# A GNN on one core: adding a group's own rows to the weighted neighbour rows in TensorE instead of VectorE

## The chip, the cores and the metric

One core of a Trainium2 chip runs the whole program. The metric is device microseconds from start to end; 0.5% is about 40 us.

## What is computed

100000 nodes of 128 channels and 50000 directed edges, sorted by their target. Two blocks follow each other, each on relu(layernorm(x)) and each added to x: three layers of a graph attention network (GAT), then three layers of a message-passing network. The change lies in the GAT layers.

```python
# one GAT layer; src and dst also hold one self loop per node
h = x @ W
s = h @ a_src
d = h @ a_dst
e = leaky_relu(s[src] + d[dst], 0.2)
w = exp(e - segment_max(e, dst)[dst])
alpha = w / (segment_sum(w, dst)[dst] + EPS)
out = segment_sum(alpha[:, None] * h[src], dst) + b
x = x + sigmoid(out)
```

Since the sum over a target's edges commutes with the product with W, the kernel sums alpha-weighted rows of x first and multiplies by W afterwards. The self loop of a node enters as the node's own row, weighted with its own share.

## The kernel before

A setup and a node pass come first (to about 2640 us): the node pass takes every node through all the layers as if it had no edges, while GpSimd (POOL) scatters and gathers lists of records. Then the edge slots get their rows (to 3080), the three calls of `gat_pass` follow (3082 to 5240), and three calls of `net_pass` end the program.

The 50000 edge slots, sorted by target, are cut into 98 groups of 512, four tiles of 128 (`U` = 4, `P` = 128). `gat_pass(l)` writes one straight program for each engine. The order on an engine is set by a list of pairs of a lag and a function: in step s the function runs for group s − lag, so every function runs once per group, in the order of the list (`flat`, line 903). Engines meet by semaphores. What matters here, for a group:

- POOL gathers the neighbours' rows `xs` by four indirect DMAs (line 1425, lag 1). SyncE (SP) loads indices, own rows `xo`, masks, and stores results; none of that is touched.
- VectorE (DVE) forms the dot products of `xs` with a vector (`source_dots`, line 1236, lag 5). Every seventh group it does the softmax's small operations for seven groups at once, on 28 partitions, alternating with small transposes by TensorE (PE): `logits`, `arguments`, `sum_carry`, `columns` and others, lags 6 to 9. They leave the two shares of each slot, of the neighbour and of itself, in `cols`.
- ScalarE (ACT) scales the neighbours' rows: `scale` (line 1538, lag 16) writes xw = share × xs.
- DVE adds the own rows: `add_self` (line 1245, lag 17), xw = own share × xo + xw, one instruction for each of the four tiles, since the share is a scalar of the partition.
- PE transposes the four tiles into a PSUM bank: `turn` (line 1492, lag 18). DVE sums along the edges of each target with a scan, `sum_edges` (line 1255, lag 19). PE multiplies by W and adds the bias: `multiply` (lines 1499, 1502, lag 20). ACT forms a tanh and half rows, DVE the new rows: `new_rows` (line 1269, lag 22), once per group.
- In layers 0 and 1 PE turns the new rows (`turn_back`, line 1519), ACT copies them, PE forms two dots per slot (`dot`, line 1525). In the last layer PE instead adds raw rows and own rows by identity products (`join_rows`, lines 1510 and 1512), and DVE has the statistics of the next layernorm on top.

The two functions that the change touches, with the waits that it moves (`ready` waits only where its last argument is positive; `landed` waits for a DMA):

Of the kernel before, what the change touches and what calls it, by code (L numbers as in the profile page):

```python
# [9 lines left out]
P = 128  # L10
U = 4
# [18 lines left out]
SG = 7  # L30
# [126 lines left out]
def build(nc, x, edges, edge_w, dst_rows, src_lookups, bnd_rows, bnd_cols, bnd_numbers, slot_numbers, node_numbers,  # L157
# [3 lines left out]
    ALU, ACT = mybir.AluOpType, mybir.ActivationFunctionType  # L161
    V, S, T, Q = nc.vector, nc.scalar, nc.tensor, nc.gpsimd
# [25 lines left out]
    with ExitStack() as ctx:  # L188
        def sb(name, shape, dt=f32, c=None):
            return (c or ctx).enter_context(nc.sbuf_tensor(name, shape, dt))  # L190
# [4 lines left out]
        def sem(name):  # L195
            in_phase.append(nc.alloc_semaphore(name=name))
            return in_phase[-1]
# [18 lines left out]
        banks = [ctx.enter_context(nc.psum_tensor(f"bank{k}", [P, U, P], f32)) for k in range(8)]  # L216
        flat_banks = [b[:, :, :].rearrange("p u e -> p (u e)") for b in banks]

        ident = sb("ident", [P, P])
# [690 lines left out]
        def ready(eng, sem, n):  # L910

            if n > 0:
                eng.wait_ge(sem, n)

        def of_ring(name, n, shape=(P, U, P), dt=f32, c=None):
            return [sb(f"{name}{k}", list(shape), dt, c) for k in range(n)]
# [4 lines left out]
        def landed(eng, sem, g, each=16):  # L921

            eng.wait_ge(sem[g % len(sem)], (g // len(sem) + 1) * each)
# [103 lines left out]
        def gat_pass(l, rows_before, gathered_before):  # L1027
# [3 lines left out]
            XR, OR = FIRST if l == 0 else 20, 9  # L1031
# [10 lines left out]
            sdot, scaled, selfed, turned, summed, product, tanh, half, new, joined, back, copied, dotted, dots_out = (  # L1042
                sem(f"g{l}_{k}") for k in ("source_dots", "scaled", "self_added", "turned", "summed", "product", "tanh", "half",
                                           "new_rows", "rows_joined", "turned_back", "copied", "dotted", "dots_copied"))
# [5 lines left out]
            with ExitStack() as c2:  # L1050
                gi = of_ring(f"g{l}_gi", 6, (P, U, MW), i32, c2)
                xs, xo = rows_before or of_ring(f"g{l}_xs", XR, c=c2), of_ring(f"g{l}_xo", OR, c=c2)
                gb = of_ring(f"g{l}_gb", 4, (P, U * P), c=c2)
                xw, acc = of_ring(f"g{l}_xw", 3, c=c2), of_ring(f"g{l}_acc", 3, (C, U * P), c=c2)
                th, xh, xn = of_ring(f"g{l}_th", 2, c=c2), of_ring(f"g{l}_xh", 3, c=c2), of_ring(f"g{l}_xn", XN, c=c2)
                xr = of_ring(f"g{l}_xr", 4, c=c2) if last_layer else None
                if last_layer:
                    hn = of_ring(f"g{l}_hn", 3, c=c2)
                    es = of_ring(f"g{l}_es", 2, (P, SG, U, NF), c=c2)
                    st = of_ring(f"g{l}_st", 2, (P, SG * U, 6), c=c2)  # L1060
                    ms = of_ring(f"g{l}_ms", 2, (P, 4, SG * U), c=c2)
# [11 lines left out]
                cols = of_ring(f"g{l}_cols", 2, (P, 2, ST), c=c2)  # L1073
# [8 lines left out]
                def column(g, k, u):  # L1082
                    return cols[g // SG % 2][:, k, g % SG * U + u:g % SG * U + u + 1]

                with nc.Block() as block:
                    @block.vector
                    def _(v):
# [4 lines left out]
                        def pre_seen():  # L1092
# [11 lines left out]
                                                   op0=ALU.mult, op1=ALU.max))  # L1104
# [134 lines left out]
                            last.then_inc(sdot, 1)  # L1239

                        def add_self(g):
                            v.wait_ge(scaled, g + 1)
                            landed(v, ol, g)
                            for u in range(U):
                                last = V.scalar_tensor_tensor(out=xw[g % 3][:, u, :], in0=xo[g % OR][:, u, :],
                                                              scalar=column(g, 1, u), in1=xw[g % 3][:, u, :],
                                                              op0=ALU.mult, op1=ALU.add)
                            last.then_inc(selfed, 1)

                        def sum_edges(g):  # L1250
                            v.wait_ge(turned, g + 1)
# [33 lines left out]
                        def scales(g):  # L1285
# [21 lines left out]
                            for k in range(NEWTON):  # L1307
# [9 lines left out]
                            marks["scales", s] = n_norm[0]  # L1317

                        flat(GE, [(6, logits), (7, arguments), (8, sum_carry), (9, columns), (5, source_dots), (17, add_self),
                                  (6, max_carry), (7, sums), (8, shares), (19, sum_edges), (22, new_rows)]  # L1320
                             + ([(22, stats), (22, scales)] if last_layer else []))
# [110 lines left out]
                    def _(pe):  # L1432
# [55 lines left out]
                        def turn(g):  # L1488
                            pe.wait_ge(selfed, g + 1)
                            ready(pe, summed, g - 1)  # L1490
                            for u in range(U):
                                last = T.transpose(banks[g % 2][:, u, :], xw[g % 3][:, u, :], ident[:, :])
                            last.then_inc(turned, 1)

                        def multiply(g):
# [26 lines left out]
                        def dot(g):  # L1522
                            pe.wait_ge(copied, g + 1)
                            ready(pe, dots_out, g)
                            T.matmul(flat_banks[5][0:2, :], lhsT=v_own[:, l + 1, :], rhs=nT[g % 2][:, :],
                                     start=True, stop=True).then_inc(dotted, 1)
                        flat(GE, [(6, max_to_row), (8, sums_to_column), (18, turn), (20, multiply)]
                             + [(5, dots_to_rows), (6, max_to_column), (7, sums_to_row), (8, to_columns)]
                             + ([(19, join_rows)] if last_layer else [(23, turn_back), (24, dot)]))
# [366 lines left out]
        with ExitStack() as c3:  # L1896
            first_rows = of_ring("g0_xs", FIRST, c=c3)
            first_gathered = [nc.alloc_semaphore(name=f"g0_gathered{k}") for k in range(FIRST)]
            edges_pass(first_rows, first_gathered)
            in_phase.extend(first_gathered)  # L1900
            gat_pass(0, first_rows, first_gathered)
        for l in range(1, LAYERS):
            gat_pass(l, [], [])
# [70 lines left out]
```

## Time and profile before

| | us |
|---|---|
| median of 3 runs | 8018.68 (8008.94 to 8047.11) |
| the profiled execution | 8033.12 |
| its span | 8031.3 |
| busy in the span: PE, DVE | 5535.7 (69%), 4449.5 (55%) |
| busy in the span: ACT, POOL | 3480.3 (43%), 4233.0 (53%) |

Busy shares over the whole span mix phases with different limits; what a GAT layer is worth has to be read in its own stretches. In rows of the trace, `x4` is a count of instructions, and the text after `<-` in brackets is what ended the idle time ahead. An fp32 matmul can stand as more than one instruction there. The names of releasers are inferred from semaphores whose numbers are used again from phase to phase, so that in the GAT layers a name that belongs to the setup (`p_rows<-in_x_dram,p_es`) stands for a signal of PE.

### The profile page before, as it was taken

The page shows a single profiled execution, that of the slowest core. Times are in us where ns is not written, and L with a number is a line of the kernel's source. Part 1 is how long each engine was busy: PE and PEld are TensorE (multiplying, and loading weights), DVE is VectorE, ACT ScalarE, POOL GpSimd, SP SyncE. Part 2 cuts the span into 40 slices and gives each one's busy share as a digit, 9 for nine tenths or more (in the row PEclk, how much of TensorE's full clock was granted, in tenths as well). Part 3 has the DMA queues.
Part 4 walks back from the last instruction along what each step waited for, and adds up shares of the span by engine and source line. Part 5 has one row for each costly group of instructions (what it writes and reads, how often), then busy time and mean ns, then how long its engine had stood idle before and what let it go on. Part 6 is the DMA issues. An engine that isn't in the chain of part 4 may idle for free. (4 is left out here: it accounts for less than half of the span.)

```text
span 8031.3 us, 106158 instructions
## 1 busy us (share of the span) xinstructions
PE 5535.7 (69%) x23702; PEld 3202.0 (40%) x23702; DVE 4449.5 (55%) x12357; ACT 3480.3 (43%) x7690; POOL 4233.0 (53%) x4317
## 2 busy tenths in 40 slices
PE   3555459999999255764667366768879996665655
PEld 2222226666666112332334133445545653332322
DVE  4323228888887168665667488834434443333333
ACT  2323228888887265543455255622222222222222
POOL 5777777781000410653664555246645654666656
PEclk8767669999999688777678687878889998888888
DMA  5334337877665354553555377645546664333332
GB/s 153 119 118 128 108 115 232 239 232 239 239 241 198 101 169 151 164 155 115 154 158 167 117 223 228 225 140 166 163 150 200 208 196 122 103 102 99 105 96 81
DMA packets 873060, 1288.64 MB, mean 160 GB/s; under 512 B 290838, under 2 KB 343799, under 8 KB 866139
## 3 DMA queue, kind: packets, MB, share of 16 engines
q1 hardware_dynamic: 729954, 1051.71, 40.0%
q0 software_dynamic: 142688, 232.29, 12.4%
q8 instruction: 148, 2.42, 0.1%
q14 instruction: 270, 2.21, 0.1%
HBM read 634.34 MB, written 654.88 MB: 161 GB/s over the span
## 5 line engine op out<-in xcount | busy, mean ns | idle before, releaser
L1425 POOL DMA_INDIRECT g_xs<-table,g_gi x1048 | 1069.1, 1020 | 1199.4 <-DMA g_gi<-lookups 456.3
L1719 POOL DMA_INDIRECT n_xs<-table,n_gi x1176 | 1194.2, 1016 | 920.0 <-DMA n_gi<-lookups 464.1
L1862 DVE TENSOR_TENSOR_SCAN n_dT<-n_km,n_dT,bank 128x512 f32<-128x512 uint8 x291 | 372.0, 1278 | 1567.9 <-PE bank L1747 587.2
L693 PE MATMUL bank<-n_xT,gat_w 128*128 128x512 f32 (+1 forms) x1176 | 646.2, 689 | 223.0 <-issue 198.3
L712 PE MATMUL bank<-n_zT,wn 128*128 128x512 f32 (+1 forms) x1176 | 612.0, 656 | 150.3 <-issue 142.5
L1730 POOL DMA_INDIRECT out_dram<-n_xn,n_eo x392 | 437.7, 1117 | 345.9 <-ACT n_xn L1844 226.1
L1021 POOL DMA_INDIRECT g_xs<-table,en_src_first x128 | 121.1, 946 | 884.6 <-DMA en_src_first<-in_src_lookups_dram 845.9
L1822 ACT ACTIVATE n_eT<-bank,edge_b 128x512 f32<-128x512 f32 x294 | 202.3, 688 | 849.4 <-PE bank L1764 519.0
L885 DVE COPY n_ro<-bank 128x512 f32<-128x512 f32 (+1 forms) x392 | 259.1, 687 | 487.1 <-remote 295.8
L872 DVE COPY n_ro<-bank 128x512 f32<-128x512 f32 x392 | 258.4, 683 | 407.3 <-remote 342.7
L661 POOL DMA_INDIRECT p_lk<-node_map,p_gi x392 | 398.2, 1016 | 123.7 <-issue 116.8
L1795 PE MATMUL bank<-n_dT,wn 128*128 128x512 f32 x196 | 159.0, 905 | 437.9 <-ACT n_yT L1839 371.0
L633 POOL DMA_INDIRECT node_map<-p_es x392 | 393.6, 1004 | 119.6 <-issue 117.4
L1815 ACT ACTIVATE n_sT<-bank 128x512 f32<-128x512 f32 x294 | 175.6, 597 | 640.6 <-DMA decays<-g_gm 399.7
L628 POOL DMA_INDIRECT p_rows<-in_x_dram,p_es x392 | 384.0, 980 | 124.7 <-issue 117.6
L693 PEld LDWEIGHTS bank<-n_xT,gat_w 128*128 128x128 f32 x1176 | 236.2, 218 | 479.3 <-issue 453.6
L1538 ACT ACTIVATE g_xw<-g_xs,g_cols 128x128 f32<-128x128 f32 x1176 | 371.1, 387 | 114.4 <-DVE g_cols L1227 82.7
L762 ACT ACTIVATE n_sg<-bank,gat_b 128x512 f32<-128x512 f32 (+1 forms) x588 | 366.4, 679 | 116.6 <-remote 84.7
L722 PE MATMUL bank<-ident,n_zT 128*128 128x128 f32 (+1 forms) x2352 | 330.8, 286 | 118.8 <-issue 92.9
L1502 PE MATMUL bank<-gat_w,g_acc 128*128 128x128 f32 x2352 | 401.1, 322 | 0.0
L773 ACT ACTIVATE n_zT<-bank,node_b 128x512 f32<-128x512 f32 (+1 forms) x588 | 364.3, 678 | 70.7 <-remote 39.4
L703 PE MATMUL bank<-ident,n_xT 128*128 128x128 f32 (+1 forms) x2352 | 323.2, 286 | 94.2 <-issue 93.3
(268 smaller groups left out, 13496.6 us busy)
## 6 DMA issues: line engine op xcount, KB each, us to landing
table<-n_ro SPq DMA_DIRECT2D x768, 256.0 KB
g_gb<-decays SPq DMA_DIRECT2D x294, 256.0 KB
n_xd<-table SPq DMA_DIRECT2D x294, 256.0 KB
table<-g_xn SPq DMA_DIRECT2D x196, 256.0 KB
g_xo<-table SPq DMA_DIRECT2D x196, 256.0 KB
edge_feats<-n_eT SPq DMA_DIRECT2D x196, 256.0 KB
table<-n_xn SPq DMA_DIRECT2D x196, 256.0 KB
n_ea<-edge_feats SPq DMA_DIRECT2D x196, 256.0 KB
```

Source lines behind the costliest of these rows:

```text
L628: q.indirect_dma_start(out=edge_rows[b][:, u, :], out_offset=None, in_=x, in_offset=bass.IndirectOffsetOnAxis(ap=es[b][:, u, DSTI:DSTI + 1 ...
L633: q.indirect_dma_start(out=node_map, out_offset=bass.IndirectOffsetOnAxis(ap=es[b][:, u, OUTL:OUTL + 1].bitcast(i32), axis=0), in_=es[b][: ...
L661: q.indirect_dma_start(out=lk[b][:, u, :], out_offset=None, in_=node_map, in_offset=bass.IndirectOffsetOnAxis(ap=gi[b][:, u:u + 1], axis=0 ...
L693: T.matmul(banks[2 + m][:, :, 0:p], lhsT=gat_w[:, m, :], rhs=xT[m][g][:, :, 0:p], start=True, stop=True).then_inc(d_mm[m], 1)
L712: T.matmul(banks[2 + m][:, :, 0:p], lhsT=wn[m][:, 0, :], rhs=zT[m][g][:, :, 0:p], start=True, stop=True).then_inc(c_mm[m], 1)
L762: S.activation(sg[m][g][:, :, 0:p], banks[2 + m][:, :, 0:p], ACT.Sigmoid, bias=gat_b[:, m:m + 1]).then_inc(d_sg[m], 1)
L1425: q.indirect_dma_start(out=xs[g % XR][:, u, :], out_offset=None, in_=tables[l], in_offset=bass.IndirectOffsetOnAxis(ap=gi[(g - G0) % 6][:, ...
L1502: last = T.matmul(to[:, u, :], lhsT=acc[g % 3][:, u * P:(u + 1) * P], rhs=gat_w[:, l, :], start=False, stop=True, skip_group_check=True)
L1538: last = S.activation(xw[g % 3][:, u, :], xs[g % XR][:, u, :], ACT.Copy, scale=column(g, 0, u))
L1719: q.indirect_dma_start(out=xs[g][:, u, :], out_offset=None, in_=tables[L], in_offset=bass.IndirectOffsetOnAxis(ap=gi[g][:, u, slot_word:sl ...
L1730: q.indirect_dma_start(out=out, out_offset=bass.IndirectOffsetOnAxis(ap=eo[g][:, u, OUTF:OUTF + 1].bitcast(i32), axis=0), in_=xn[g][:, u, ...
L1862: V.tensor_tensor_scan(in_order(dT[g][:, :]), kept(g), in_order(flat_banks[1]), 0.0 if begins(g) else carry(dT[g.before(1)]), ALU.mult, AL ...
```

## The change

`add_self` on DVE no longer adds: it writes own share × xo for all four tiles with one instruction, the shares read as a broadcast operand, into a new ring `xv` of two buffers. It waits for the own rows, as before, and for the turn of the group two before, which is the last reader of the buffer; it no longer waits for ACT's scaling. `turn` on PE transposes and adds in one: for each tile a matmul of xw with the identity opens a sum in PSUM, and one of xv with the identity closes it. It now waits for ACT's scaling itself.

```diff
+                xv = of_ring(f"g{l}_xv", 2, c=c2)
...
                         def add_self(g):
-                            v.wait_ge(scaled, g + 1)
                             landed(v, ol, g)
-                            for u in range(U):
-                                last = V.scalar_tensor_tensor(out=xw[g % 3][:, u, :], in0=xo[g % OR][:, u, :],
-                                                              scalar=column(g, 1, u), in1=xw[g % 3][:, u, :],
-                                                              op0=ALU.mult, op1=ALU.add)
-                            last.then_inc(selfed, 1)
+                            ready(v, turned, g - 1)
+                            i = g % SG * U
+                            V.tensor_tensor(xv[g % 2][:, :, :], xo[g % OR][:, :, :],
+                                            cols[g // SG % 2][:, 1, i:i + U].unsqueeze(2).broadcast_to([P, U, P]),
+                                            ALU.mult).then_inc(selfed, 1)
...
                         def turn(g):
                             pe.wait_ge(selfed, g + 1)
                             ready(pe, summed, g - 1)
+                            pe.wait_ge(scaled, g + 1)
                             for u in range(U):
-                                last = T.transpose(banks[g % 2][:, u, :], xw[g % 3][:, u, :], ident[:, :])
+                                T.matmul(banks[g % 2][:, u, :], lhsT=xw[g % 3][:, u, :], rhs=ident[:, :],
+                                         start=True, stop=False, skip_group_check=True)
+                                last = T.matmul(banks[g % 2][:, u, :], lhsT=xv[g % 2][:, u, :], rhs=ident[:, :],
+                                                start=False, stop=True, skip_group_check=True)
                             last.then_inc(turned, 1)
```

The lists of lags are unchanged, so nothing changes its place on any engine, and no DMA is added, moved or dropped. DVE in layer 1 before, in the step ahead of a softmax step and its beginning (numbers behind a name are those of ring buffers; `bank6` holds the softmax's transposes):

```order
L1245 SCALAR_TENSOR_TENSOR g1_xw2<-g1_xo8,g1_cols1,g1_xw2 128x128 x4
L1255 SCALAR_TENSOR_TENSOR g1_acc0<-g1_gb2,g1_acc2,bank0 128x512
L1269 SCALAR_TENSOR_TENSOR g1_xn3<-g1_th1,g1_xh0 128x512
L1138 TENSOR_TENSOR g1_t00<-bank6,g1_sc0 28x128
L1140 SCALAR_TENSOR_TENSOR g1_ee0<-g1_t00 28x128
```

The same place on DVE after (line numbers up to `add_self` are one further, from the scan on as before, and past the turn four further):

```order
L1246 TENSOR_TENSOR g1_xv0<-g1_xo8,g1_cols1 128x512
L1255 SCALAR_TENSOR_TENSOR g1_acc0<-g1_gb2,g1_acc2,bank0 128x512
L1269 SCALAR_TENSOR_TENSOR g1_xn3<-g1_th1,g1_xh0 128x512
L1139 TENSOR_TENSOR g1_t00<-bank6,g1_sc0 28x128
L1141 SCALAR_TENSOR_TENSOR g1_ee0<-g1_t00 28x128
```

Four instructions have become one; neighbours and places are the same. PE in layer 1 before, from one group's turn to the next and the first softmax transpose behind it (`brow` is the bias, `v_own` the vectors of the dots):

```order
L1492 MATMUL bank0<-ident,g1_xw0 128x128 x4
L1499 MATMUL bank2<-brow3_1,ones3 128x512
L1502 MATMUL bank2<-gat_w,g1_acc1 128x128 x4
L1519 MATMUL bank4<-ident,g1_xn1 128x128 x4
L1525 MATMUL bank5<-g1_nT0,v_own 2x512
L1492 MATMUL bank1<-ident,g1_xw1 128x128 x4
L1499 MATMUL bank3<-brow3_1,ones3 128x512
L1502 MATMUL bank3<-gat_w,g1_acc2 128x128 x4
L1447 MATMUL bank6<-ident,g1_zz0 28x128
```

The same place on PE after; of the first turn the fourth and last tile is shown, of the second the first:

```order
L1493 MATMUL bank0<-ident,g1_xw0 128x128
L1495 MATMUL bank0<-ident,g1_xv0 128x128
L1503 MATMUL bank2<-brow3_1,ones3 128x512
L1506 MATMUL bank2<-gat_w,g1_acc1 128x128 x4
L1523 MATMUL bank4<-ident,g1_xn1 128x128 x4
L1529 MATMUL bank5<-g1_nT0,v_own 2x512
L1493 MATMUL bank1<-ident,g1_xw1 128x128
L1495 MATMUL bank1<-ident,g1_xv1 128x128
```

A turn of four instructions of the program has become one of eight, two to each tile, in the same place between the small transposes and the products with W.

## Rows read from the trace of the kernel before

**Rows 1.** Busy us and instructions by engine, bodies and tails of the three layers.
```profile
core 0: us, PE busy (x) PEld busy (x) DVE busy (x) ACT busy (x) POOL busy (x), PEclk, DMA share, GB/s
3200.00:3600.00 400.00, 275.54 (x1210) 151.69 (x1210) 279.31 (x1022) 200.03 (x488) 239.07 (x236) 0.75 0.55 159
3625.00:3705.00 80.00, 73.43 (x400) 41.19 (x399) 69.23 (x181) 64.56 (x152) 0.00 (x0) 0.98 0.56 178
3900.00:4300.00 400.00, 258.77 (x1182) 140.46 (x1181) 270.85 (x982) 196.91 (x480) 248.87 (x240) 0.77 0.55 162
4360.00:4440.00 80.00, 73.39 (x395) 41.13 (x393) 67.96 (x179) 64.00 (x150) 0.00 (x0) 0.97 0.54 176
4600.00:5100.00 500.00, 342.25 (x1268) 192.57 (x1267) 411.41 (x1628) 260.02 (x686) 281.48 (x276) 0.79 0.71 220
5125.00:5226.00 101.00, 81.62 (x343) 46.68 (x341) 97.32 (x328) 72.71 (x192) 0.00 (x0) 0.91 0.68 233
```

**Rows 2.** The same view for line 1269 alone, three bodies; one instruction a group.
```profile
3200.00:3600.00 400.00, 39.47 (x60) 0.75 0.55 159
3900.00:4300.00 400.00, 38.86 (x59) 0.77 0.55 162
4600.00:5100.00 500.00, 44.93 (x68) 0.79 0.71 220
```

**Rows 3.** VectorE in order of time, a plain stretch of layer 1.
```profile
3948.24 0.67 DVE L1269 SCALAR_TENSOR_TENSOR g_xn<-g_th,g_xh 128x512 f32<-128x512 f32 x1
...
3949.67 1.15 DVE L1245 SCALAR_TENSOR_TENSOR g_xw<-g_xo,g_cols,g_xw 128x128 f32<-128x128 f32 x4
...
3951.93 0.66 DVE L1269 SCALAR_TENSOR_TENSOR g_xn<-g_th,g_xh 128x512 f32<-128x512 f32 x1
```

**Rows 4.** TensorE in order of time, the same stretch.
```profile
3948.39 0.60 PE L1519 MATMUL bank<-ident,g_xn 128*128 128x128 f32 x4
...
3949.87 0.66 PE L1492 MATMUL bank<-ident,g_xw 128*128 128x128 f32 x4
...
3950.78 1.16 PE L1502 MATMUL bank<-gat_w,g_acc 128*128 128x128 f32 x8
3951.77 0.60 PE L1519 MATMUL bank<-ident,g_xn 128*128 128x128 f32 x4
```

**Rows 5.** TensorE, then VectorE, in order of time around one stall.
```profile
3974.40 0.22 PE L1469 MATMUL bank<-ident,g_pr 28*1 28x28 f32 x1
...
3982.33 0.17 DVE L1193 COPY g_pc<-bank 1x28 f32<-1x28 f32 x1 [6.25 <-DMA p_rows<-in_x_dram,p_es]
```

**Rows 6.** Busy windows of the node pass, with POOL's transfers and without.
```profile
600.00:800.00 200.00, 119.59 (x334) 58.84 (x333) 63.88 (x166) 61.51 (x121) 158.25 (x174) 0.71 0.41 130
2000.00:2200.00 200.00, 199.74 (x1004) 129.32 (x1003) 177.31 (x490) 176.72 (x368) 0.00 (x0) 1.00 0.70 241
```

**Rows 7.** Groups of instructions by line: busy us, mean ns, idle before.
```profile
L1245 DVE SCALAR_TENSOR_TENSOR g_xw<-g_xo,g_cols,g_xw 128x128 f32<-128x128 f32 x1176 | 333.1, 339 | 71.2 <-ACT g_xw L1538 61.6 <-issue 7.9 <-DMA g_xo<-table 0.9
...
L1492 PE MATMUL bank<-ident,g_xw 128*128 128x128 f32 x1176 | 227.6, 325 | 70.2 <-DVE g_acc L1255 48.2 <-issue 11.8 <-DVE g_xw L1245 8.9
L1869 DVE TENSOR_TENSOR n_mT<-bank,n_eT 128x512 f32<-128x512 f32 x294 | 196.0, 667 | 20.6 <-ACT n_eT L1822 20.3
...
L1510 PE MATMUL bank<-g_xo,ident 128*128 128x512 f32 x196 | 136.1, 784 | 43.4 <-ACT g_xh L1547 31.9 <-issue 11.5
```

**Rows 8.** Windows of rows 1 for line 1492, the turn; TensorE busy, then weight loads.
```profile
3200.00:3600.00 400.00, 49.01 (x242) 31.70 (x243) 0.75 0.55 159
3625.00:3705.00 80.00, 11.67 (x72) 7.54 (x72) 0.98 0.56 178
3900.00:4300.00 400.00, 44.95 (x232) 29.26 (x232) 0.77 0.55 162
```

**Rows 9.** The same for line 1502, the products with W, bodies of layers 0 and 1.
```profile
3200.00:3600.00 400.00, 85.08 (x480) 71.89 (x480) 0.75 0.55 159
3900.00:4300.00 400.00, 77.55 (x472) 65.22 (x472) 0.77 0.55 162
```

## Prediction

> **What bounds the kernel now.** The change touches only the three GAT layers, so I cut the busy windows there. Each layer has two regimes. In its body GpSimd still gathers neighbour rows, and no engine is full: in layer 0, TensorE (PE) works 275.54 of 400 us, VectorE (DVE) 279.31, GpSimd (POOL) 239.07, at a granted clock of 0.75, a mix of TensorE's two levels of 2.4 and 1.2 GHz [rows 1]. Once the gathers are over a tail of about 80 to 100 us is left, POOL at 0: there PE works 73.43 of 80 us in layer 0 and 73.39 of 80 in layer 1, clock 0.97 to 0.98, while in layer 2 DVE is the full one, 97.32 of 101, beside PE's 81.62 [rows 1]. The body makes 60, 59 and 68 groups in its windows [rows 2], so 6.67, 6.78 and 7.35 us a group, about 80 groups a layer, 240 in all.
>
> The timeline shows what a body group is made of where nothing stalls. DVE goes from one "new rows" operation at 3948.24 to the next at 3951.93, 3.69 us without a gap: it sets that pace [rows 3]. PE goes from one transposing block to the next in 3951.77 − 3948.39 = 3.38 us, with little to spare [rows 4]. Every seven groups come the small softmax operations, in three heavier steps. And DVE stalls: in layer 1's body it is idle for 400 − 270.85 = 129 us, 0.32 of the time [rows 1]. In one such stall PE's last softmax transpose ends at 3974.40 + 0.22 = 3974.62, but DVE starts the operation that needs it only at 3982.33, after 6.25 us of idleness [rows 5]. The node pass has the same stamp: with POOL's indirect transfers running PE gets through 334 records in 200 us (0.60 us each), and with POOL still 1004 (0.20 each) [rows 6]. So three things share a seven-group round of 7 × 6.78 = 47.5 us: stalls, 0.32 × 47.5 = 15.2; four plain groups, 4 × 3.69 = 14.8; and three softmax steps with the remaining 17.5, 5.8 each.
>
> **The change part by part.** *DVE, out and in.* Four 128x128 scaled additions, 1.15 us as a block [rows 3], become one 128x512 product. The nearest rows are a DVE addition of two 128x512 tiles, 667 ns [rows 7], and the 128x512 scaled addition at 0.67 [rows 3]; I take 0.67, as the counts and shapes are the same; the bounds are the 0.34 of a quarter of its columns and the 1.15 of the block that it replaces, a change of ±0.4 us a group that matters only where DVE leads. So DVE gets 0.47 us a group back, 138 us over 294 groups if every one counted.
>
> The Trainium skill (VectorE: DVE Perf Modes, section on the TRN2 errata) says that each VectorE instruction on SBUF operands carries a fixed latency. By it one instruction in place of four saves three such latencies. The trace agrees: 339 ns for 128 columns [rows 7], but 0.67 us, and not 1.36, for 512 [rows 3].
>
> *DVE's waits.* The wait for ScalarE's scaling leaves DVE. It was worth at most 61.6 us in the whole program [rows 7], and ScalarE is late there because the same late PE signals hold it, so I take 0 (range −62 to 0). New is the wait for the turn two groups back, needed to reuse the second of two product buffers. The scan of that same group stands a little further on in DVE's same step and waits for the same turn, so the wait is only moved ahead, past the product and, in softmax steps, the carry and share operations: what could fill the time before it no longer does. In plain groups that is the product's 0.67 us at most, 240 × 0.67 = 161 in all, and only if DVE has nothing to spare once PE leads. I take 0. Behind the wait on DVE stand the scan and the new rows, and for the scan the product with W on PE.
>
> *PE, out and in.* Four transposes leave, eight plain fp32 matmuls of the same size come. A transpose shows as one record (1176 in 294 groups), an fp32 matmul as two (the identity product on 196 records for 98 groups) [rows 7]: 4 records become 16. Four transposes last 0.66 us and four fp32 matmuls, 8 records, 1.16 [rows 4], so 0.125 us per further record: 16 records take 1.16 + 8 × 0.125 = 2.16; two blocks back to back by their starts (0.99 from this block to the next) 1.98. I take 2.06: **+1.4 us a group at the full clock**. At the body's mix a turn costs 49.01 / 60.5 = 0.81 and 44.95 / 58 = 0.78 in layers 0 and 1 [rows 8], and eight matmul records 85.08 / 60 = 1.42 and 77.55 / 59 = 1.31 [rows 9]; twice the latter less the former is +2.0 and +1.85.
>
> *PE's new wait.* The turn itself now waits for ScalarE, which it did before by way of DVE: 0.
>
> *The tails.* 18 turns a layer fall into each (72 records of one to a transpose) [rows 8]. In layers 0 and 1 PE is 0.92 full, so 18 × 1.4 = 25 goes to the end, each. In layer 2 PE has 81.62 + 25.2 = 106.8, at 0.92 full 116 against 101: +15. DVE's saving counts for nothing there. Together **+65**.
>
> *The body.* A plain group goes from DVE's 3.69 to PE's 3.38 + 1.4 = 4.78, or +1.1; four of them +4.4 in a round. The three softmax steps have room (5.8 against 4.8) and may take DVE's saving, between 0 and −1.4; I take −0.4, since PE now stands close behind. So +4 a round, and 240 / 7 = 34 rounds: **+137**. Below, the body could absorb all (0); above, the whole added work at the mixed clock is 240 × 2.0 = 480.
>
> *The late signals.* If only the transfers decide how late PE's signals are, they add 0. If lateness counts PE's records, 1210 / 60 = 20 a group [rows 1, 2] become 32, and the stalls, 0.32 of 240 × 6.95 = 1668 us, or 534, grow by 12 / 20: +320. The transfers are unchanged, and the body already passes its records faster (400 / 1210 = 0.33 us) than the node pass does, so the number of records is not all of it. I take a quarter, **+80**.
>
> Sum: 8033 (the profiled execution's own time) + 65 + 137 + 80 = 8315. This execution stands 14 us above the median of 8018.68, so the forecast is **8301**.
>
> **The rivals.**
> *The body absorbs it* (chance 0.16). PE has 125 of 400 us free there, and at the full clock 60 × 1.4 = 84 fits. Against: at the clock of these windows PE would reach 275.54 + 60 × 2.0 = 396 of 400, and the free time lies in the stalls, not in the plain groups. Only the tails count: 8033 + 65 − 14 = 8084.
> *Lateness counts records* (0.20). For it the 334 records of the node pass, against it what was said above. 8033 + 65 + 137 + 320 − 14 = 8541.
> *PE's products are cheap and DVE's saving comes through* (0.08, the other side). Say eight products into an open sum last x longer than four transposes do. With x = 0 PE stays at 3.38 and leads DVE's 3.22: four plain groups gain 0.31 each, three softmax steps 0.47, layer 2's tail 18 × 0.47, so 34 × 2.65 + 8 = 98: 8033 − 98 − 14 = 7921. For it: DVE does set the plain groups [rows 3]. Against: two records for each identity product [rows 7], where this needs the time of half of one. It decides from x = 0.5 downwards.
> *Gain and loss cancel* (0.05). At x = 0.5, one record to each product, 8 in all: plain groups 3.88, +0.19 × 4 × 34 = +26; softmax steps −0.47 × 3 × 34 = −48; tails +0.5 × 36 − 8 = +10. That is 8033 − 12 − 14 = 8007. The same rows speak against it.
> *More passes than two* (0.05). With four passes a matmul the turn is 32 records, 4.0 us, or +3.3: plain groups 6.7, +3.0 × 4 × 34 = 408; softmax steps 6.7 against 5.8, 3 × 34 × 0.9 = 92; tails 54 × 3.3 = 178; lateness 80 × 28 / 12 = 187. That is 8033 + 865 − 14 = 8884. Against: two records, 0.125 us each, in every fp32 matmul shown.
> The Trainium skill (FP8 and Floating Point Precision, section TensorE Precision Notes) has true FP32 go through the array in 4 passes. The trace shows two records for each such matmul, and the measured block decides.
>
> **How the numbers follow.** The forecast holds 0.46, and its own range is 8190 to 8410: body +60 to +200, lateness 0 to +130. For 8 in 10 I reach down to 8080 (absorbed) and up to 8550 (lateness by records), leaving out what is faster and four passes. About 40 us, 0.5%, is what a measurement of this kernel can tell from no change. Faster 0.08; within it 0.05; slower 0.87: all the rest.
>
> **What the profile after would show.** Right: turn blocks of 16 records, about 2.05 us at full clock; the new product at 0.67 and once a group; in the tails 18 turns and PE still full, 25 us longer; in plain groups DVE waiting for PE with 4.8 us from one "new rows" to the next; DVE's idle share above 0.32. Wrong: plain groups still at 3.7 or less (the body absorbs, or DVE led), stalls in proportion to records (rounds of 60 us and more), or a granted clock in the body so much higher that PE's older work shrinks by as much as the turn grows. That last would also bring the forecast down towards 8084.

## The result: slower by 1.5%, less than half of what was forecast

The changed kernel took 8144.16 us (median of 9 runs, 8117.28 to 8175.39), the kernel before 8016.28 us on the same occasions (10 runs, 8004.52 to 8067.11): a ratio of 1.0147, 95% interval 1.0121 to 1.0172, about +118 us. The forecast was 8301, +282 on the 8018.68 known then. The direction was right, and the time lies inside the wide range of 8080 to 8550, but below the forecast's own 8190 to 8410, and the size was wrong by more than a factor of two.

The profiled execution took 8127.3 us with a span of 8125.6. What the rest of the program takes varies between executions by tens of us, so I compare the GAT section alone: from the first instruction of line 1269 (new rows) in layer 0 to the last in layer 2. It took 2088.7 us before (3136.3 to 5225.0) and 2197.2 after (3145.9 to 5343.1), +108.5. A further pair of profiles on another occasion gave 2088.2 and 2194.6, +106.4. I use +107.

Busy windows of the changed kernel, bodies and tails as in [rows 1] (window and its length; busy us and instructions of PE, of its weight loads, of DVE, ACT, POOL; granted clock, DMA share, GB/s):

```profile
3200.00:3600.00 400.00, 329.46 (x1850) 227.35 (x1850) 246.14 (x816) 193.55 (x473) 242.05 (x232) 0.87 0.54 155
3645.00:3725.00 80.00, 79.94 (x522) 56.75 (x523) 56.22 (x123) 54.84 (x131) 0.00 (x0) 1.00 0.54 162
3950.00:4350.00 400.00, 325.15 (x1864) 223.63 (x1864) 242.11 (x798) 191.91 (x466) 245.41 (x233) 0.88 0.55 158
4416.00:4496.00 80.00, 79.70 (x506) 57.41 (x507) 54.28 (x119) 53.64 (x129) 0.00 (x0) 0.96 0.52 153
4700.00:5200.00 500.00, 387.44 (x2009) 272.42 (x2008) 370.95 (x1386) 252.32 (x662) 270.85 (x263) 0.87 0.69 212
5236.00:5337.00 101.00, 96.79 (x544) 69.19 (x542) 86.93 (x264) 67.65 (x177) 0.00 (x0) 0.97 0.71 227
```

The same for line 1269 alone, the three bodies, to be read with [rows 2]:

```profile
3200.00:3600.00 400.00, 37.73 (x57) 0.87 0.54 155
...
3950.00:4350.00 400.00, 38.39 (x58) 0.88 0.55 158
...
4700.00:5200.00 500.00, 43.67 (x67) 0.87 0.69 212
```

57, 58 and 67 groups in place of 60, 59 and 68: the bodies slow down little (the forecast's +137 and +80, spread over 240 groups, would leave about 53, 52 and 61). In the tails of layers 0 and 1 PE is now full (79.94 and 79.70 of 80). PE in one tail group of the changed kernel, in order of time (start, us), to be read with [rows 4]:

```profile
4432.56 1.02 PE L1529 MATMUL bank<-g_nT,v_own 128*2 128x512 f32 x2
4433.51 0.49 PE L1493 MATMUL bank<-ident,g_xw 128*128 128x128 f32 x2
4433.84 0.39 PE L1495 MATMUL bank<-ident,g_xv 128*128 128x128 f32 x2
...
4435.18 0.39 PE L1495 MATMUL bank<-ident,g_xv 128*128 128x128 f32 x2
4435.50 0.38 PE L1503 MATMUL bank<-brow,ones 3*128 3x512 bf16 x1
...
4437.34 1.02 PE L1529 MATMUL bank<-g_nT,v_own 128*2 128x512 f32 x2
```

The turn of 16 records runs from 4433.51 to 4435.18 + 0.39 = 4435.57, 2.06 us, and PE comes round every 4437.34 − 4432.56 = 4.78 us: both as forecast. DVE in the same stretch and in the first plain groups of layer 1's body:

```profile
4432.70 0.67 DVE L1269 SCALAR_TENSOR_TENSOR g_xn<-g_th,g_xh 128x512 f32<-128x512 f32 x1
...
4435.67 0.69 DVE L1246 TENSOR_TENSOR g_xv<-g_xo,g_cols 128x512 f32<-128x512 f32 x1 [1.46 <-PE bank L1495]
...
4437.47 0.67 DVE L1269 SCALAR_TENSOR_TENSOR g_xn<-g_th,g_xh 128x512 f32<-128x512 f32 x1
```

```profile
3893.59 0.65 DVE L1269 SCALAR_TENSOR_TENSOR g_xn<-g_th,g_xh 128x512 f32<-128x512 f32 x1
...
3896.81 0.66 DVE L1269 SCALAR_TENSOR_TENSOR g_xn<-g_th,g_xh 128x512 f32<-128x512 f32 x1
...
3900.03 0.65 DVE L1269 SCALAR_TENSOR_TENSOR g_xn<-g_th,g_xh 128x512 f32<-128x512 f32 x1
```

In the tail DVE follows PE, 4.77 us a group, idle 1.46 us ahead of its product until the turn is done. But these plain groups of the body, the first of the layer, pass at 3.22 us, faster than before (3.69), though PE needs 4.78 for each. That is the row that contradicts the forecast. Over the whole body of layer 1 the four plain steps of a round have medians of 3.47, 3.23, 3.76 and 7.50 us, against 3.80, 3.69, 3.69 and 3.69 before: three stay near or below the old pace, and the last, just ahead of the softmax steps, waits.

### The profile page after: what moved, and what is told of

It is laid out like the page before. It is cut to its first block and busy times, and to the rows that moved or that the text cites. A ratio compares the mean times of both kernels' runs of the same rounds, so it can differ in the third digit from the quotient of the medians.

```text
span 8125.6 us, 112332 instructions
## 1 busy us (share of the span) xinstructions
PE 5855.0 (72%) x27230; PEld 3612.2 (44%) x27230; DVE 4321.6 (53%) x11475; ACT 3487.5 (43%) x7690; POOL 4231.3 (52%) x4317
## 5 line engine op out<-in xcount | busy, mean ns | idle before, releaser
L1493 PE MATMUL bank<-ident,g_xw 128*128 128x128 f32 x2352 | 523.9, 307 | 47.9 <-issue 35.8
L1495 PE MATMUL bank<-ident,g_xv 128*128 128x128 f32 x2352 | 497.4, 295 | 17.9 <-issue 17.2
L1493 PEld LDWEIGHTS bank<-ident,g_xw 128*128 128x128 f32 x2352 | 400.7, 211 | 215.2 <-issue 191.9
```

Of the source, the lines that this page charges most:

```text
L1493: T.matmul(banks[g % 2][:, u, :], lhsT=xw[g % 3][:, u, :], rhs=ident[:, :], start=True, stop=False, skip_group_check=True)
L1495: last = T.matmul(banks[g % 2][:, u, :], lhsT=xv[g % 2][:, u, :], rhs=ident[:, :], start=False, stop=True, skip_group_check=True)
```

## The experiments

Kernels of one set ran on the same chip, beside the kernel before; that one took 7792 and 7800 us in two of the sets and 8016 to 8056 in the others, so ratios are taken within a set. Theories at first: "absorbed" (TensorE's longer turn fills its own idle time in the body, and VectorE's saving is worth little) against "cancelled" (the turn costs what was forecast, and VectorE's saving gives it back).

**TensorE's half alone.** `half_ident` is 0.5 times the identity.

```diff
-    last = T.transpose(banks[g % 2][:, u, :], xw[g % 3][:, u, :], ident[:, :])
+    T.matmul(banks[g % 2][:, u, :], lhsT=xw[g % 3][:, u, :], rhs=half_ident[:, :], start=True, stop=False)
+    last = T.matmul(banks[g % 2][:, u, :], lhsT=xw[g % 3][:, u, :], rhs=half_ident[:, :], start=False, stop=True)
```

> VectorE as before (four scaled additions into xw); on TensorE only, each transpose becomes two fp32 matmuls of the same xw with half the identity, summed in PSUM: 16 records a turn, as in the changed kernel. Theory 'absorbed' (in the body the pace is set by late signals and the softmax round trips, TensorE's longer turn fills its own waiting time there, and VectorE's saving is worth little): about the time of the changed kernel, 8130 to 8170 us, tails longer by 20 us a layer. Theory 'cancelled' (the longer turn costs in the body about what was forecast, and VectorE's 0.47 us a group gives most of it back): 8016 + 118 + about 100 = 8235 us, with plain groups at 4.7 us or more in the body.

Measured: ratio 1.0176 (1.0141 to 1.0212), 7929.1 against 7792.25 us. That is near "absorbed" (1.4% to 1.9%), and below the 2.7% of "cancelled".

**VectorE's half alone**: the changed kernel with the old transposes of xw.

```diff
-    T.matmul(banks[g % 2][:, u, :], lhsT=xw[g % 3][:, u, :], rhs=ident[:, :], start=True, stop=False)
-    last = T.matmul(banks[g % 2][:, u, :], lhsT=xv[g % 2][:, u, :], rhs=ident[:, :], start=False, stop=True)
+    last = T.transpose(banks[g % 2][:, u, :], xw[g % 3][:, u, :], ident[:, :])
```

> TensorE as before (four transposes of xw a group), VectorE as in the changed kernel (one product into xv, with its waits). xv is not added, so the own rows are left out of the sum. Theory 'cancelled': VectorE's 0.47 us counts in nearly every body group and in layer 2's tail, so about 100 us faster than before, 7915 us. Theory 'absorbed': only layer 2's tail, where VectorE is full, and some softmax steps gain, 8 to 30 us: 7985 to 8010 us, within what can be told from no change.

Measured: 0.9934 (0.9896 to 0.9972), about −51 us: between the two theories, and above what "absorbed" allows. Its profiled execution, 20 us below its median, has a GAT section of 1994.1 us, 94 less than the kernel before in other sets and near "cancelled"; how large the gain is between these two stays open. Neither theory explains both halves.

**The same pair without gathers in layers 1 and 2.** POOL's indirect gathers are replaced by direct loads from SP:

```diff
+    def load_rows(g):   # SP, lag 1, only if l > 0; there POOL issues nothing
+        landed(sp, ix, g)
+        ready(sp, scaled, g - XR + 1)
+        for u in range(U):
+            sp.dma_start(xs[g % XR][:, u, :], group_rows(tables[l], g)[:, u, :]).then_inc(gx[g % XR], 16)
```

> The kernel before, with the indirect gathers of layers 1 and 2 replaced by direct DMAs of as many bytes from SyncE (the neighbours' rows are then the group's own rows, so another sum is computed); layer 0 keeps its gathers. If the late signals come with GpSimd's indirect transfers, the stalls go and a seven-group round takes about 14.8 + 17.5 = 32 us in place of 47.5: 2 us a group less over some 75 groups of each of two layers, 7700 to 7760 us. If the stalls belong to the softmax round trips or to SyncE's queue, layers 1 and 2 stay as they are: 7960 to 8060 us.

> The changed kernel with the same replacement in layers 1 and 2. With the stalls gone, the cover of the longer turn is gone: if a plain group then costs TensorE's 4.8 us in place of VectorE's 3.7, the change costs in layers 1 and 2 about 0.57 us a group or more, with tails and layer 0 some 150 us against the same kernel with the old turn. If the buffers between the engines let TensorE work the turns off during the softmax steps, it costs only tails and layer 0: 50 to 70 us.

Measured: 0.9521 (0.9480 to 0.9562) and 0.9561 (0.9520 to 0.9603) of the kernel before, 7421.02 and 7442.56 us against 7792.25. The stalls do belong to the indirect gathers: without them layers 1 and 2 fall from 734.1 and 786.1 us (each from the last new rows of the layer before to its own last) to 506.7 and 634.6. And with the cover gone the change costs less and not more: 543.6 and 624.5 us, +36.9 in layer 1 and −10.1 in layer 2. My 150 us were wrong, and the rounds show why. Line 1269 over one round of layer 1, old turn, then new turn:

```profile
3787.49 0.65 DVE L1269 SCALAR_TENSOR_TENSOR g_xn<-g_th,g_xh 128x512 f32<-128x512 f32 x1
...
3791.29 0.65 DVE L1269 SCALAR_TENSOR_TENSOR g_xn<-g_th,g_xh 128x512 f32<-128x512 f32 x1
...
3802.31 0.65 DVE L1269 SCALAR_TENSOR_TENSOR g_xn<-g_th,g_xh 128x512 f32<-128x512 f32 x1
...
3807.41 0.65 DVE L1269 SCALAR_TENSOR_TENSOR g_xn<-g_th,g_xh 128x512 f32<-128x512 f32 x1
...
3814.09 0.65 DVE L1269 SCALAR_TENSOR_TENSOR g_xn<-g_th,g_xh 128x512 f32<-128x512 f32 x1
...
3820.66 0.65 DVE L1269 SCALAR_TENSOR_TENSOR g_xn<-g_th,g_xh 128x512 f32<-128x512 f32 x1
```

```profile
3739.95 0.65 DVE L1269 SCALAR_TENSOR_TENSOR g_xn<-g_th,g_xh 128x512 f32<-128x512 f32 x1
...
3743.30 0.65 DVE L1269 SCALAR_TENSOR_TENSOR g_xn<-g_th,g_xh 128x512 f32<-128x512 f32 x1
...
3754.02 0.67 DVE L1269 SCALAR_TENSOR_TENSOR g_xn<-g_th,g_xh 128x512 f32<-128x512 f32 x1
...
3762.51 0.65 DVE L1269 SCALAR_TENSOR_TENSOR g_xn<-g_th,g_xh 128x512 f32<-128x512 f32 x1
...
3768.67 0.65 DVE L1269 SCALAR_TENSOR_TENSOR g_xn<-g_th,g_xh 128x512 f32<-128x512 f32 x1
...
3774.78 0.65 DVE L1269 SCALAR_TENSOR_TENSOR g_xn<-g_th,g_xh 128x512 f32<-128x512 f32 x1
```

With the new turn the four plain groups take 14.1 us in place of 14.8, and the first softmax step 8.5 in place of 5.1: there PE catches up. On the mean of ten rounds a round goes from 32.8 to 34.8 us. Layers 1 and 2 in these two kernels (windows of whole rounds, columns as above), old turn, then new:

```profile
3693.00:3955.50 262.50, 228.58 (x1128) 128.51 (x1127) 257.21 (x952) 187.22 (x455) 0.00 (x0) 0.88 0.78 229
4205.00:4506.00 301.00, 229.68 (x895) 131.61 (x896) 291.74 (x1165) 186.32 (x496) 0.00 (x0) 0.85 0.87 262
```

```profile
3638.50:3951.00 312.50, 311.96 (x2024) 219.98 (x2024) 262.91 (x883) 214.06 (x513) 0.00 (x0) 1.00 0.76 219
4186.00:4470.00 284.00, 259.20 (x1464) 185.86 (x1462) 267.02 (x1010) 185.75 (x485) 0.00 (x0) 0.97 0.88 269
```

DVE was full in both layers (257.21 of 262.5, 291.74 of 301). Now PE is full in layer 1 (311.96 of 312.5, nine rounds of 34.7), in softmax steps too; in layer 2 DVE stays the fuller one (267.02 of 284) and a round shrinks from 43.0 to about 41. So I formed another theory, **the sum over a round**: the rings and the two banks between the engines are enough to spread work over a round, which takes the larger of the two engines' sums, with stalls on top.

**The pair again, a longer turn, and a balance.** `direct_triple` feeds xv in two halves (12 products, 24 records); the balance makes the change only where PE has room:

```diff
+    def by_product(g):
+        return g < 80 if last_layer else 7 <= g < 80 and g % SG in (1, 2, 3, 4)
```

> The kernel before once more, for a profile from the chip on which the three other kernels of this set run. Theory 'the sum over a round' (the buffers between the engines spread work over a round of seven groups, so a round takes the larger of VectorE's and TensorE's sums, with stalls on top): where nothing stalls, a round of layer 1 is VectorE's 32.7 us and one of layer 2 43.0 us. Rival 'group by group': the same here; the two differ for the changed kernel.

> The changed kernel, for its ratio and its profile on this chip. Both theories: 1.2% to 1.8% slower. 'The sum over a round': TensorE's 7 x 4.78 + 1.2 = 34.7 us a round in layers 0 and 1 where nothing stalls, 2 us more than before, with plain groups at 3.2 us and the catching up in the softmax steps; in layer 2 rounds of 40.9 us, 2.1 less than before, and what else is lost is in tails (48 us) and stalls. 'Group by group': plain groups of 4.8 us in the bodies of all three layers.

> The changed kernel with direct loads in layers 1 and 2 (as in the earlier pair, so another sum is computed) and with a third identity product per tile: xv enters in two halves, each times half the identity, 24 records a turn in place of 16. 'The sum over a round': TensorE has 1.0 us more a group, so a round of layer 1 goes from 34.7 to 41.7 us, and one of layer 2, where VectorE led with 40.9, to between 41 and 44. 'Group by group' (only plain groups lose, softmax steps have room): 34.7 + 4 x 1.0 = 38.7 us in layer 1.

> The change made only where TensorE has room: in layers 0 and 1 for four groups of each round of seven (and none of the last 18 groups or the first seven), in layer 2 for the first 80 groups; the other groups are added on VectorE and transposed as before. By 'the sum over a round' a round of layers 0 and 1 is the larger of 32.7 - 4 x 0.47 = 30.8 on VectorE and 24.9 + 4 x 1.4 = 30.5 on TensorE, 1.9 less than before, and one of layer 2 2.1 less: 11 rounds each of three layers, about 65 us less, of which later signals may take back 20 to 40: 0.3% to 0.6% faster than before. By 'group by group' four groups of a round still lose about 1 us each: 60 us or more slower.

Measured: the kernel before once more 8049.87 us, the changed one 1.0125 (1.0088 to 1.0161) of it. Rounds without gathers and with 24 records: 41.0 us in layer 1 (41.7 by the sum, 38.7 by single groups) and 43.1 in layer 2: the sum over a round holds. But the balanced kernel is slower, 1.0041 (1.0018 to 1.0064), with a GAT section of 2139.9 us, +51: the sum over a round forecast a gain of about 65, and the stalls took more than it. I read this as stalls that grow with PE's work even where PE leads nothing. By its time, or by its records?

**Work of no use on TensorE**, ahead of the transposes, in the bank that they then overwrite: three wide products, 6 records, in one kernel; twelve small transposes, 12 records, in another (and 36 in a later one).

```diff
+    for k in range(3):
+        T.matmul(banks[g % 2][:, 0:2, :], lhsT=ident[:, :], rhs=xw[g % 3][:, 0:2, :], start=True, stop=True)
```

```diff
+    for k in range(12):
+        T.transpose(banks[g % 2][0:ST, 0, 0:ST], ident[0:ST, 0:ST], ident[0:ST, 0:ST])
```

> The kernel before, with TensorE work of no use ahead of each turn's transposes: three identity products of 256 columns into the same bank, which the transposes then overwrite: 6 records more a group and, at 0.25 us for 256 columns, 1.5 us, about the time that the change adds, in half its records. Theory 'late by time' (TensorE's signals come later by the time that its work takes): as the kernel with only TensorE's half of the change, 1.5% to 1.9% slower, layer 2 with its fill about 36 us longer. Rival 'late by records': tails and rounds of layers 0 and 1 as in that kernel, but half of the stalls' part, about 18 us in layer 2: 1.1% to 1.4% slower.

> The kernel before, with twelve transposes of 28 by 28 ahead of each turn's transposes in the same bank, overwritten by them: as many records more a group as in the change (12), in a part of the time (0.4 to 0.7 us estimated from the softmax's transposes). 'Late by records': the stalls' part in full, layer 2 with its fill about 36 us longer, the whole 0.7% to 1.2% slower. 'Late by time': a third to a half of it: layer 2 with its fill 5 to 18 us longer, the whole 0.2% to 0.6% slower.

Measured: 1.0126 (1.0099 to 1.0154) with few wide ones, 1.0092 (1.0063 to 1.0120) with many small ones, whose twelve records delay the transposes by only 0.40 us:

```profile
4427.05 0.48 PE L1492 MATMUL bank<-ident 28*28 28x28 f32 x12
4427.45 0.66 PE L1494 MATMUL bank<-ident,g_xw 128*128 128x128 f32 x4
```

Both ratios are those of "late by records", but layer 2 grew by 28 and 25 us, each between the two theories' numbers. Two more kernels followed, the twelve without gathers in layers 1 and 2, and 36 with them.

> Twelve small transposes a group ahead of each turn, with direct loads in layers 1 and 2 (so another sum is computed). If the loss needs GpSimd's indirect transfers: layer 1 from the last new rows of layer 0 to its own 507 + 5 us, layer 2 635 + 5 us (tails, 0.4 us a turn), against + 29 and + 25 with the gathers. If the small transposes cost by themselves: + 25 us or more in each here too.

> The kernel before with 36 small transposes ahead of each turn, 36 records more and about 1.2 us. 'Late by records': the stalls of the twelve (about 60 us in the GAT layers) times three, with some 45 us of tails and rounds: 200 to 240 us, 2.4% to 3% slower. 'Late by time': less than six wide products of 1.4 us cost, 80 to 107 us, 1.0% to 1.3% slower.

Measured: without gathers the twelve cost 512.6 − 506.7 = 5.9 us in layer 1 and 637.5 − 634.6 = 2.9 in layer 2: nothing but tails. With gathers 36 of them make the kernel slower by 1.0307 (1.0264 to 1.0351), the GAT section 2301.0 us, +212. So the loss beyond the tails needs the gathers. That it follows the records is argued only, by the table below. The GAT sections are set against the 2088.5 us of the two profiles of before, which come from other sets (between those two they differed by 0.5 us). The fourth column is worked out from the kernels without gathers, from tails and from the sums over rounds:

| kernel | records more a group | GAT section | of it rounds and tails | rest, stalls | stalls per record |
|---|---|---|---|---|---|
| few wide | 6 | +107 | 81 | 26 | 4.3 |
| changed kernel | 12 | +107 | 64 | 43 | 3.6 |
| TensorE's half | 12 | +129 | 81 | 48 | 4.0 |
| many small | 12 | +70 | 15 | 55 | 4.6 |
| 36 small | 36 | +212 | 44 | 168 | 4.7 |

(The 64 are 37 in layer 1, −10 in layer 2 and 37 in layer 0, where the gathers were not taken away and I assume layer 1's value; 81 has layer 2's tail, +7, in place of −10; 15 takes the 5.9 of layer 1 twice and the 2.9 of layer 2; 44 are tails, 31, and 22 rounds of 24.9 + 7 x 1.2 = 33.3 on PE against 32.7, 13.)

These five lie between 3.6 and 4.7 us a record, but three things keep that from being shown. First, the split is an estimate: layer 0 of the changed kernel, gathers and all, grew by only 28 and 24 us (from its first new rows to its last, 568.4 and 568.5 before, 596.3 and 592.6 after), less than the 37 assumed for its rounds and tails. Each section is also one execution, and the unchanged layer 0 of the old turn without gathers in layers 1 and 2 took 563.5, 5 us from those of the kernel before. Second, the balanced kernel does not fit: 51 us of loss in place of 65 of gain are 116, for 6.7 records a group on the mean, 17 each. Part of that may be VectorE's saving that does not come through, as in the next experiment.

Third, the granted clock was not held equal. In layer 1's body (3900 to 4300) it was 0.77 before and 0.77 with 12 and with 36 small transposes, but 0.88 with the few wide products (PE was busy 331.85 of 400 us with the 36 and 316.51 with the wide ones). With it PE's older work took less time: the products with W 1.23 us a group in layer 1's body, against 1.50 with twelve small ones. PE's busy time a group, over groups 8 to 75 of the three layers, was 4.7 us before, 5.6 with the few wide, 5.2 with twelve small, 6.2 with 36, 5.7 with TensorE's half and in the changed kernel. Set against these 0.9, 0.5, 1.5, 1.0 and 1.0 us more, the losses of 107, 70, 212, 129 and 107 are about as proportional as to the records. So time at the clock that was granted remains a rival.

**VectorE's saving without TensorE's cost.** ScalarE makes the product of own share and own row, VectorE adds it at once; in layer 2, and for four groups of seven in layers 0 and 1.

```diff
+    V.tensor_tensor(xw[g % 3][:, :, :], xw[g % 3][:, :, :], xv[g % 2][:, :, :], ALU.add).then_inc(selfed, 1)
...
+    last = S.activation(xv[g % 2][:, u, :], xo[g % OR][:, u, :], ACT.Copy, scale=column(g, 1, u))
```

> VectorE's saving without TensorE's cost: the product own share x own row is made by ScalarE (four scalings more a group, about 1.26 us) into the ring of two, VectorE adds it to xw with one 128x512 addition (0.67 in place of 1.15 us), TensorE transposes as before. In layer 2 for all groups, in layers 0 and 1 for four of each seven up to group 79. If VectorE's 0.47 us counts where VectorE leads a round: 11 rounds x (1.9 + 1.9 + 3.3) + 8 in layer 2's tail = 86 us, 0.7% to 1.1% faster; if stalls take its place, as they did where TensorE got longer, 0 to 0.4% faster; slower if ScalarE's wait for own rows holds its exponentials up.

> The earlier kernel with ScalarE's product, mended in one place: ScalarE signals that the neighbours' rows are read before it makes the product of the own rows, so that GpSimd's next gather does not wait for the product (it did, 32.6 us in 400 of layer 2), and the first seven groups of each layer are left as before. If those waits ate VectorE's saving: 0.4% to 0.9% faster than before. If the stalls take it in any case: within 0.3%.

Measured: 0.9987 (0.9969 to 1.0006) and 0.9988 (0.9959 to 1.0018): no difference that can be told. In 400 us of the first, POOL waited for ScalarE's product:

```profile
POOL g_xs L1433 <- ACT g_xv L1551: 32.6, 3, 13.3
```

Without that wait it came out the same. The GAT sections do not decide it: 2099.5 us in the slowest execution of the first, 2049.8 in the fastest of the second, against 2088.5. No kernel was found that beats the kernel before for certain. VectorE's half alone did (0.66%), but it leaves the own rows out; where its gain goes once ScalarE makes the product stays open.

## Why the prediction was wrong

**The body, +137: this step failed.** "A plain group goes from DVE's 3.69 to PE's 3.38 + 1.4 = 4.78 … four of them +4.4 in a round", and that for 34 rounds of all three layers. Plain groups did not slow down by that: on the mean of the two pairs of profiles, the four of a round took 18.0 us against 17.5 in layer 0 and 19.5 against 19.8 in layer 1, since PE had run ahead, and its debt was paid in the last of them and in the first softmax step. What counts is the round, and there PE's 34.7 us stand against DVE's 32.8, +2.0 and not +4. In layer 2, whose plain groups take DVE 4.6 us, DVE still leads and a round gets about 2 shorter; I had reckoned layer 2 as the others. Without gathers, tails taken off, the bodies give +18 in layer 1, −16 in layer 2 and, by layer 1's value, +18 in layer 0: some +20 in place of +137. The +18 for layer 0 is assumed; with its gathers that layer grew by about 26 in all, some 18 of it in its tail, so +20 is rather too much. The prediction's sign of "the body absorbs it" (8084), plain groups at 3.7 or less, is what most plain groups showed, but the added work was not absorbed: it came due within the round.

**The tails, +65:** right in kind (PE full, 4.78 us a group), too high in size. The last 22 steps took 78.4, 79.8 and 99.7 us before, 96.0, 101.7 and 106.7 after; with the second pair, +45. Probably not all 18 turns meet a full PE: the first steps still have softmax work, the last ones drain. That is not shown.

**The late signals, +80:** the quarter of 320 that I took was too much by about half; the rest of the sum is 107 − 45 − 20 = 42, or 52 if layer 0's body grew by 8 only. Stalls did grow with PE's work while gathers ran, so the term was right in kind. Counted by records they are about 4 us over the whole GAT section for each record a group, a small part of what proportion to all 20 older ones would give; the rival "lateness counts records" had them at 320, nearly eight times too dear. Whether records or time set them stays open, and so does the reason that I gave for a quarter; the quarter itself was a guess.

**The costs of single operations** held: the product 0.68 us (0.67 forecast), the turn 2.06 us, DVE's idle share in layer 1's body up from 0.32 to (400 − 242.11) / 400 = 0.39. DVE's new wait for the turn shows only where PE leads. The granted clock in the bodies rose from 0.75 and 0.77 to 0.87 and 0.88, with PE busy 325.15 of 400 us in layer 1 in place of 258.77; the prediction had named that as something that would lower the time, and how much of the missing loss it explains was not separated.

**The four passes**, the rival taken from the Trainium skill (FP8 and Floating Point Precision, section TensorE Precision Notes), did not come with its price of 32 records and 4.0 us: eight fp32 products show 16 records and 2.06 us, two records each. How many passes a record holds, no run shows.

## What to carry to other kernels

Where buffers lie between two engines, cost a change over the whole period that the buffers can bridge, engine by engine and stage by stage, not instruction by instruction in the stretch that looks tightest: the period takes the larger of the sums, and an engine with room in one step pays its debt there. Where another engine's indirect transfers make signals late, further work on the waiting path can cost extra even if it is short and its engine has time. Find the layer in which the other engine leads before multiplying a gain or a loss by the number of layers.

## What the runs showed of the hardware

In the GAT layers the stalls on late signals of PE, as in [rows 5], came with POOL's indirect gathers: without them DVE was busy 257.21 of 262.5 us in layer 1. Twelve further 28x28 transposes a group, 0.40 us, cost 70 us in the GAT layers with gathers, but 2.9 to 5.9 us a layer without; the gathers in layers 1 and 2 together cost 734.1 + 786.1 − 506.7 − 634.6 = 379 us against direct loads of as many bytes (371 by the times of the runs within one set). What in the transfers holds the signals up, no run here shows. The queue `q8 instruction` also moved more where PE had more records (148 transfers in the whole program before, 175 with twelve records more, 230 with 36), but the twelve without gathers had its 175 without the loss, and none of its transfers ran in the stall of [rows 5].
